# A decoder layer on one core: weight clip as a sign, the last attention position moved forward, the last normalisations moved back

**Trace summary.** How to read it: one execution, slowest core, us unless ns; L and a number is a source line. 1 busy time by engine, 2 the same in 40 slices (tenths; PEclk the granted TensorE clock), 3 DMA queues, 4 the chain that set the end, 5 groups by cost and what they waited for, 6 DMA issues and landing times.

```text
span 197.6 us, 2045 instructions
## 1 busy us (share of the span) xinstructions
PE 158.9 (80%) x605; PEld 82.9 (42%) x605; DVE 176.5 (89%) x202; ACT 148.4 (75%) x225; POOL 136.7 (69%) x134
## 2 busy tenths in 40 slices
PE   7876889999998749969696786579999873979760
PEld 7222345443356324435453242176544432545540
DVE  1598989988999999989999999969999898889993
ACT  6598998468999424999999298762988279789740
POOL 7000059756799698998999999994798254188833
PEclk9999999999999978999999699969999995799996
DMA  5999263131211221211121131122100000001112
GB/s 151 341 418 425 109 210 108 56 97 59 58 60 53 89 71 32 76 56 53 53 53 53 56 94 63 53 67 96 55 0 2 0 0 0 3 0 39 41 50 86
DMA packets 7978, 16.71 MB, mean 85 GB/s; under 512 B 1016, under 2 KB 2304, under 8 KB 7456
## 3 DMA queue, kind: packets, MB, share of 16 engines
q1 hardware_dynamic: 7968, 16.59, 24.7%
HBM read 15.47 MB, written 1.11 MB: 84 GB/s over the span
## 4 chain that ended last, share of the span: by engine, by line
PE 26%; DVE 26%; POOL 24%; issue 12%; ACT 10%; POOLq 0%; DVEq 0%; ACTq 0%
POOL cs L927 12%; PE p_y L322 10%; DVE state L1131 7%; DVE cs L1275 3%; POOL wraw L934 3%; PE p_g L342 3%; ACT decay L650 3%; DVE p_b L1123 3%; DVE hmax L1280 2%; POOL prod L904 2%; DVE delta L1099 2%; POOL prod L910 2%; PE p_b L241 2%; PE p_g L377 2%; DVE decay L1296 2%
## 5 line engine op out<-in xcount | busy, mean ns | idle before, releaser
L927 POOL TENSOR_TENSOR cs<-state,c_ring 128x1024 f32<-128x1024 f32 (+1 forms) x32 | 74.8, 2343 | 35.3 <-DMA c_ring<-bc_dram 22.0
L1131 DVE TENSOR_TENSOR_SCAN state<-decay,p_b 128x1024 f32<-128x1024 f32 x32 | 72.8, 2279 | 1.0 <-ACT decay L650 0.9
L322 PE MATMUL p_y<-cs,ident 128*128 128x512 f32 x128 | 62.9, 617 | 1.6 <-DVE y L1182 1.6
L650 ACT ACTIVATE decay<-delta,a_neg 128x510 f32<-128x510 f32 x64 | 42.3, 711 | 5.1 <-DVE state L1131 5.0
L1123 DVE TENSOR_TENSOR p_b<-du,p_g 128x1024 f32<-128x1024 f32 x32 | 39.1, 1223 | 4.7 <-PE p_g L303 3.3
L322 PEld LDWEIGHTS p_y<-cs,ident 128*128 128x128 f32 x128 | 25.0, 197 | 22.4 <-issue 18.1
L303 PE MATMUL p_g<-bc,sel 96*128 96x512 bf16 x32 | 12.5, 391 | 11.3 <-DVE p_b L1123 10.3
L342 PE MATMUL p_g<-ident,prod 128*128 128x128 f32 x72 | 10.8, 311 | 3.2 <-POOL prod L910 2.3
L342 PEld LDWEIGHTS p_g<-ident,prod 128*128 128x128 f32 x72 | 10.2, 222 | 6.6 <-issue 4.0
L1042 POOL TENSOR_SCALAR wraw<-state 128x1024 bf16<-128x1024 f32 x7 | 7.3, 1046 | 7.3 <-ACT state L831 7.3
L303 PEld LDWEIGHTS p_g<-bc,sel 96*128 96x128 bf16 x32 | 3.2, 99 | 21.9 <-DVE p_b L1123 18.7
(11 more groups left out here) (181 smaller groups left out, 277.7 us busy)
## 6 DMA issues: line engine op xcount, KB each, us to landing
c_ring<-bc_dram SPq DMA_DIRECT2D x32, 256.0 KB, 3.2
xt_sb<-xt SPq DMA_DIRECT2D x2, 512.0 KB, 6.7
x_sb<-x SPq DMA_DIRECT2D x1, 1024.0 KB, 8.7
wraw<-wgate SPq DMA_DIRECT2D x1, 1024.0 KB, 10.7
wraw<-wup SPq DMA_DIRECT2D x1, 1024.0 KB, 12.7
wraw<-wdown SPq DMA_DIRECT2D x1, 1024.0 KB, 14.6
out<-decay SPq DMA_DIRECT2D x8, 128.0 KB, 1.9
wqkv_sb<-wqkv SPq DMA_DIRECT2D x1, 768.0 KB, 5.9
```

What stands on the lines that cost most here:

```text
L322: mm = pe.matmul(p_y[:, cols(h)], ident[:], cs[:, i % CSLOTS, cols(h)], start=(n == 0), stop=(n == DS - 1))
L650: ins = act.activation(decay[:, k, h, :, 1:S], delta[:, h, cols(c)].rearrange("p (b s) -> p b s", b=2)[:, :, 1:S], ACT.Exp, scale=a_neg[:, ...
L927: pool.tensor_tensor(cs[:, k, 0:n * BANK].rearrange("p (h t) -> p h t", h=n), state[:, b, 0:n * BANK].rearrange("p (h t) -> p h t", h=n), ...
L1131: dve.tensor_tensor_scan(state[:, i % STATES, :], decay[:, i % 2].rearrange("p h b s -> p (h b s)"), inj(i), 0.0, ALU.mult, ALU.add).then_ ...
```

**Timings so far.**

| | us |
|---|---|
| median of 3 runs | 199.06 (197.49 to 199.13) |
| profiled execution, its own time | 199.68 |
| its span, first to last instruction | 197.6 |
| VectorE busy | 176.5 (89%), of it scans 72.8, injections 39.1 |
| TensorE busy | 158.9 (80%) |
| ScalarE busy | 148.4 (75%) |
| GpSimd busy | 136.7 (69%), of it products with C 74.8 |
| granted TensorE clock, mean | 0.949 of full |

**Task.**

```python
def reference(x, ctx, ...):
    x = layernorm(x + attention(x))                 # qkv, causal softmax over 4 positions, out projection
    x = layernorm(x + ssm(ctx, z=x))                # conv, softplus(dt), scan, y = (sum C*state + D*u) * silu(z)
    return layernorm(x + ffn(x))

# ssm step, for 256 channels x 16 states
state = state * exp(d_t * A) + (d_t * u_t) * B_t ;  y_t = sum_n state * C_t

def _quant_weight(w):
    scale = mean(abs(w)) + 1e-5
    return clip(round(w / scale), -1, 1), scale
def _quant_act(x):
    s = max(abs(x), axis=-1) / 127 + 1e-5
    return clip(round(x / s), -128, 127), s
def ffn(x): # every product on quantised operands, y * xs * ws; 256 -> 1024 -> 256
    return qlinear(silu(qlinear(x, w_gate)) * qlinear(x, w_up), w_down)
```

**Patch.** Three things. The clip of the rounded weights on GpSimd is dropped, and ScalarE's last pass takes the sign of (value - MAGIC) instead of the value itself. Every step of attention position 3 comes one or two units sooner, each engine on its own, with query-key products cut 2 + 1 + 1 instead of 2 + 2; position 2 uses slots 3 to 5 of `prod` so that position 3 can fill slots 0 to 2 before it is read. At the end VectorE takes all residuals and statistics first and then normalises tiles 4 to 7, and GpSimd normalises tiles 0 to 3 instead of 0 to 2.

```diff
...
 MID = 18
 STATES = 3
 CSLOTS = 3
-VSLOT = (0, 0, 2, 0)
 
 
 def build(nc, xt, x, wqkv, wo, ctxt, inp, par, xproj, dtproj, wgate, wup, wdown, out):
...
         def inj(i):
 
             return p_b[:, (i % 2) * 2 * BANK:(i % 2 + 1) * 2 * BANK]
+
+        vslot = (0, 0, 3, 0)
+
+        pool_tiles = 4
 
         def pair(p):
 
...
 
             for t in range(NT):
 
-                sp.wait_ge(*((s_fin, t + 1) if t < POOL_TILES else (s_fin_dve, t + 1 - POOL_TILES)))
+                sp.wait_ge(*((s_fin, t + 1) if t < pool_tiles else (s_fin_dve, t + 1 - pool_tiles)))
                 sp.dma_start(out[:, t, :], fin[:, t, :]).then_inc(s_out, 16)
             sp.wait_ge(s_out, 16 * NT)
 
...
                     for e in range(2):
                         for m in range(l + 1):
                             mm = pe.matmul(p_x[:, e * 2 * P + tt * P:e * 2 * P + (tt + 1) * P],
-                                           prod[:, VSLOT[l] + m, tt * E + e * P:tt * E + (e + 1) * P], ident[:],
+                                           prod[:, vslot[l] + m, tt * E + e * P:tt * E + (e + 1) * P], ident[:],
                                            start=(m == 0), stop=(m == l))
                 if tiles[-1] == 1:
                     mm.then_inc(s_ot, 1)
...
                     turn_y(1, p_x)
                 if j == 23:
                     d_u(1)
-                if j == 26:
+                if j == 25:
                     pe.wait_ge(s_x2, 2)
                     turn_o(3, (0,))
+                if j == 26:
+                    turn_o(3, (1,))
                 if j == 27:
-                    turn_o(3, (1,))
-                if j == 28:
                     out_proj(3)
                 if j == 30:
                     pe.wait_ge(s_res1, 4)
...
                                bias=magic[:]).then_inc(s_wround, 1)
 
             def weight_out(i):
-                act.wait_ge(s_wclip, i + 1)
-                act.activation(wq[:, i, :], wraw[:, i, :], ACT.Identity, bias=nmagic[:]).then_inc(s_wq, 1)
+                act.wait_ge(s_wround, i + 1)
+                act.activation(wq[:, i, :], wraw[:, i, :], ACT.Sign, bias=nmagic[:]).then_inc(s_wq, 1)
 
             def standardise1(l):
                 act.wait_ge(s_nmr1, (1, 1, 2, 3)[l])
...
                     act.wait_ge(s_res1, 3)
                     stats(x1, 2, 1)
                 if i == 22:
+                    probs(3)
                     act.wait_ge(s_x2, 1)
                     stats(x2, 0, 2)
                     standardise1(2)
                 if i == 23:
                     act.wait_ge(s_x2, 2)
                     stats(x2, 1, 3)
-                    probs(3)
                 if i == 24:
                     standardise2(0)
                     standardise2(1)
                 if i == 26:
                     token_scale(0, 4)
                     ffn_scales(0, 4)
+                if i == 27:
+                    o_out(3)
                 if i == 28:
-                    o_out(3)
                     rounded(0)
                     rounded(1)
-                if i == 30:
+                if i == 29:
                     act.wait_ge(s_res1, 4)
                     stats(x1, 3, 4)
                 if i == 31:
...
                                    c_ring[:, i % RING, :].unsqueeze(1).to_broadcast([P, n, BANK]),
                                    ALU.mult).then_inc(s_cs, 1)
 
-            def weight_clip(i):
-                pool.wait_ge(s_wround, i + 1)
-                pool.tensor_scalar(wraw[:, i, :], wraw[:, i, :], MAGIC + 1.0, MAGIC - 1.0, ALU.min,
-                                   ALU.max).then_inc(s_wclip, 1)
-
             def root(n, lo, k, to, signal):
 
                 some = slice(lo, lo + k)
...
                     centre(1)
                 if i == 7:
                     shares(1)
-                    weighted(flat(VSLOT[1], 2), 1, 0, 2).then_inc(s_pv, 1)
+                    weighted(flat(vslot[1], 2), 1, 0, 2).then_inc(s_pv, 1)
                 if i == 8:
                     pool.wait_ge(s_qk_sb, 4)
                     pool.wait_ge(s_qkv_sb, 6)
-                    query_keys(2, 0, 2, 2)
+                    query_keys(2, 0, 2, 3)
                 if i == 9:
-                    query_keys(2, 2, 1, 4)
+                    query_keys(2, 2, 1, 5)
                 if i == 11:
                     pool.wait_ge(s_soft, 3)
                     pool.tensor_tensor(du[:, :, cols(1)], delta[:, :, cols(1)], u[:, :, cols(1)],
...
                     root(2, 0, 4, nmr, s_nmr1)
                 if i == 13:
                     shares(2)
-                    weighted(flat(VSLOT[2], 2), 2, 0, 2)
+                    weighted(flat(vslot[2], 2), 2, 0, 2)
                 if i == 14:
-                    weighted(flat(VSLOT[2] + 2, 1), 2, 2, 1).then_inc(s_pv, 1)
-                if i in (15, 16, 17):
-                    weight_clip(i - 15)
-                if i == 18:
-                    pool.wait_ge(s_qkp_sb, 4)
+                    weighted(flat(vslot[2] + 2, 1), 2, 2, 1).then_inc(s_pv, 1)
+                if i == 16:
+                    pool.wait_ge(s_qkp_sb, 3)
                     pool.wait_ge(s_ot, 2)
                     query_keys(3, 0, 2, 0)
-                if i == 19:
+                if i == 17:
+                    query_keys(3, 2, 1, 2)
+                if i == 18:
                     pool.wait_ge(s_ot, 3)
-                    query_keys(3, 2, 2, 2)
+                    query_keys(3, 3, 1, 3)
                 if i == 20:
                     root_act(1, 4, 2, nmr, s_nmr1)
-                if i == 21:
                     centre(3)
                 if i == 22:
                     root_act(3, 0, 4, nmr2, s_nmr)
+                    shares(3)
+                    pool.wait_ge(s_qkp_sb, 4)
+                    weighted(flat(vslot[3], 2), 3, 0, 2)
                 if i == 23:
-                    shares(3)
-                    weighted(flat(VSLOT[3], 2), 3, 0, 2)
-                if i == 24:
-                    weighted(flat(VSLOT[3] + 2, 2), 3, 2, 2).then_inc(s_pv, 1)
+                    weighted(flat(vslot[3] + 2, 2), 3, 2, 2).then_inc(s_pv, 1)
                 if i == 28:
                     x_ints(0)
                     x_ints(1)
...
                 pool.wait_ge(s_bn, 2 * t + 2)
                 link(pool.tensor_tensor(vv[:, t:t + 1], mv[:, t, 1:2], eps[:], ALU.add))
                 pool.tensor_tensor(rstd[:, t:t + 1], vv[:, t:t + 1], mhalf[:, 0:1], ALU.pow).then_inc(s_rstd3, 1)
-                if t >= POOL_TILES:
+                if t >= pool_tiles:
                     return
                 pool.wait_ge(s_rstd3, t + 1)
                 pool.tensor_scalar(fin[:, t, :], fin[:, t, :], mv[:, t, 0:1], rstd[:, t:t + 1], ALU.subtract,
...
                     dve.wait_ge(s_x, 16)
                     residual1(0)
                 if i == 10:
-                    score(2, 2, 0, 2, 2)
+                    score(2, 2, 0, 2, 3)
                 if i == 11:
-                    score(3, 2, 2, 1, 4)
+                    score(3, 2, 2, 1, 5)
                     highest(3, 2)
                     residual1(1)
                 if i == 12:
...
                     residual1(2)
                 if i in (20, 21):
                     residual2(i - 20, p_x)
+                if i == 19:
+                    score(4, 3, 0, 2, 0)
                 if i == 20:
-                    score(4, 3, 0, 2, 0)
-                if i == 21:
-                    score(5, 3, 2, 2, 2)
+                    score(6, 3, 2, 2, 2)
                     highest(5, 3)
-                if i == 23:
+                if i == 22:
                     inverse_sum(3)
                 if i == 25:
                     largest_token(0, 4).then_inc(s_xs, 1)
...
                 last_ints(q)
             settle(NT - 4)
             for t in range(NT - 3, NT):
-                normalise(t - 2)
                 settle(t)
-            normalise(NT - 2)
-            normalise(NT - 1)
+            for t in range(pool_tiles, NT):
+                normalise(t)
 
 
 # ---- launch: one core; inputs in the layouts that the engines read ----
```

More of the change, by code:

```diff
@@ L164, in build @@
             sem, ["s_ot", "s_ot_sb", "s_oproj", "s_res1", "s_var", "s_rstd", "s_nmr1", "s_x1", "s_sz"])
-        s_wabs, s_wtot, s_wscale, s_winv, s_wround, s_wclip, s_wq = map(
-            sem, ["s_wabs", "s_wtot", "s_wscale", "s_winv", "s_wround", "s_wclip", "s_wq"])
+        s_wabs, s_wtot, s_wscale, s_winv, s_wround, s_wq = map(
+            sem, ["s_wabs", "s_wtot", "s_wscale", "s_winv", "s_wround", "s_wq"])
         s_brep, s_dbu, s_decay, s_scan, s_cs, s_cs_dve, s_sum = map(
```

**Effect.** Slower: a run takes 1.9% more time than it did.

| | before | after |
|---|---|---|
| median | 198.88 us (197.49 to 199.13, 4 runs) | 201.90 us (201.53 to 203.96, 4 runs) |
| ratio | 1 | 1.019, 95% interval 1.012 to 1.027 |
| the profiled execution, its own time; span | 199.68; 197.6 | 201.77; 199.7 |
| VectorE busy | 176.5 | 176.5 |
| GpSimd busy | 136.7 | 132.1 |

The forecast was 197.4 us, in a range of 195.8 to 199.2. The kernel became 3.0 us slower; that it is slower is clear of the noise, that it is slower by over 2% is not. Some executions are slower as a whole; ratios leave them out, medians count them.

What follows compares the result with a forecast made beforehand. VectorE was taken to bound the kernel where the change acts. The 1.74 us stall stays, 0.7 us is gained before the gating and 0.9 at the end: sum 1.6 us, giving 197.4 us, range 195.8 to 199.2.

Steps and rivals of the forecast that it cites:

- Where VectorE waits: Injection starting at 128.45 us: its B row, now behind TensorE's turn, is needed 3.4 us earlier, supplied only 2.5 earlier.
- The size of the stall: VectorE's wait for late B rows: about 0.4 us at full clock, 2.4 at half; taken as unchanged at 1.74 us.
- the first unit: First of the two units after the moved turn on TensorE: VectorE stall taken as 1.4 us.
- the next: Unit following the first one after the moved turn: VectorE stall taken as 0.3 us.
- the 1.74 us of before: VectorE idle before an injection in the kernel before, its B row late from TensorE; forecast to stay.
- The 0.7 us before the gating: VectorE's idle of 0.74 us before the gating of y: forecast to go, gaining 0.7 us.
- a closed chain: TensorE's work from 129.7 to 155 us, said to start 2.7 us sooner, removing the idle before the gating.
- The tail: Kernel's end: VectorE gives three normalisations of 0.4 us to GpSimd; last moments 1.0 to 1.1 us earlier, gain 0.9.
- the wait of 0.71 us for the last root: VectorE's last normalisation waits 0.71 us for its root at the kernel's end.
- the four stores: Stores at the kernel's end, 0.4 us apart instead of 1.4: may give back 0.2 us.
- The sign: ScalarE's last pass keeps its 2.0 us if the sign needs no table; dropped clips pay nothing by themselves.
- The prediction's way to a slower time: Sign needs its own ScalarE table, 1.28 us a load; scans held some 3 us: 201.2 us; chance of slower 0.07.

**Why the prediction was wrong: one B row sooner, and a half clock behind it.**

The prediction was 197.4 us; the kernel took 201.9, and 202.6 when run again, 1.9% above the kernel before both times. The main cause is the place of the last position's turn on TensorE. It moved ahead of a B row that VectorE wants 3.4 us sooner, while the values it waits for came only 2.3 us sooner, and after the longer wait TensorE ran at half clock. With the turn and projection alone put back one unit (and ScalarE's steps behind them) the kernel took 198.5 us, and with these alone taken one unit early in the kernel before it took 204.8.

1. **Where VectorE waits: right.** The prediction said that the need for the B row comes 3.4 us earlier and the supply only 2.5. The values were forecast for 127.0 us and were ready at 127.94 in an execution that ran 0.72 us late by then, so near 127.2; before, it was 129.54.

2. **The size of the stall: the step that failed.** I took 1.4 us for the first unit and 0.3 for the next, and called that a draw with the 1.74 us of before. Measured were 1.73 and 1.37 us, and 1.96 and 1.12 in a second profile.
   - The first unit was worked out too low. The 1.4 us are the middle of 0.4 at full clock and 2.4 at half, but the numbers beside them give more: 1.74 us of stall at half clock, plus 3.4, less 2.5, is 2.6, and 1.7 less for a turn at full clock is 0.9. With TensorE kept busy by spare matmuls in its wait before the turn the granted clock stayed at 1.00 and the stalls were 1.06 and 0.30 us; the time was 199.35 us.
   - The 0.3 us for the second unit had no reason given. I had the turn alone slowed by the half clock, as in the profile of before. But B row and sum run behind the turn on the same engine: in the kernel after the clock fell late in the turn (2.43 us, of 2.05 at full clock), and the sum of that unit took 2.99 us instead of 1.88. That is most of the second stall.
   - So of 3.10 us of stall 1.36 belong to the place at full clock, and 1.74 to the half clock (0.50 in the record, that is 1.2 of 2.4 GHz) after a wait of 3.3 us.

3. **The stall of before was taken as a constant: also wrong.** After a wait of 2.3 us the clock fell in the profile of the kernel before (turn 3.65 us, stall 1.74). It did not fall in two others with the same order around the turn, the kernel before with only sign and tail changed and that with only the tail changed (same wait, turn 2.02 us, no stall there). After waits of 3.3, 3.4 and 5.8 us it fell in all three profiles that have them, both of the kernel after and that with the turn alone taken early. The half clock costs VectorE the same in either order: 3.10 - 1.36 = 1.74 us in the new, 1.91 - 0.17 = 1.74 in the old. So the place alone costs 1.2 us at either clock, and the place and the half clock together 2.9 against a kernel before whose clock did not fall; the medians differ by 3.0 and 3.7. That the fall comes more often in the new order would explain the larger figure, but with so few profiles it is not shown. The Trainium skill, page "TensorE: Matmul & The Clock Gate", Part 1, says that the number of slow matmuls at a kernel's start differs from run to run of one kernel. The turns of 3.65 and 2.02 us after one and the same wait fit that, though they stand inside a kernel and not at its start.

4. **The 0.7 us before the gating: not gained.** The prediction took TensorE's work from the turn to the gating of y as a closed chain that ends sooner when it starts 2.7 us sooner. The turn started 2.3 us sooner (128.09 less 0.72, against 129.69), yet the idle there was 0.81 us (before 0.74), and 0.76 in the kernel with the turn put back, which has no stall at the turn at all. TensorE had caught up by 144.62 us, where it idled 1.57 us for VectorE. The last B row had to wait there until VectorE freed its place, and from it to the gating TensorE waited for no other engine: 12.5 us in the kernel after, 12.4 in the kernel before and in that with the turn put back. A chain of work that is closed on one engine does not say that starting it sooner ends it sooner, as long as a link of it waits for another engine.

5. **The tail: right in kind, a third of the size.** Three normalisations taken out from between the statistics, and the wait of 0.71 us for the last root, were to give 0.9 us. The wait went, but in the traces the gain is 0.33 us (from the end of the last maximum to the end of the span 10.69 and 10.36 us). Without normalisations between them the last statistics ended 0.69 us earlier, not 1.0 to 1.1: the step from tile to tile shrank from 1.37 to 1.06 us, 0.31 and not 0.4 for each of three, and 0.24 were lost again. The loss is where GpSimd's fourth normalisation, from 190.10 to 191.60 us, lies over VectorE's last two roundings, which took 1.00 us together instead of 0.76. The overlap goes with it in every profile: in all six profiles with the fourth normalisation on GpSimd, that of the tail alone too, the roundings took 1.00 us and the normalisation 1.50, and in both without it the roundings took 0.76 and GpSimd's normalisations 1.23 at most. The Trainium skill, page "SBUF — State Buffer", section "Who interferes with whom", says that GpSimd and VectorE in some of its modes share a pair of ports, and that whoever comes second is blocked for the whole instruction. The trace shows both slowed by about a quarter of a microsecond while they overlap, and neither held back for the whole of the other, so it agrees in that they hinder each other and not in how; that the ports are the reason is argued, not shown. And the four stores, 0.4 us apart, cost 0.3: from the last normalisation's end to the end of the span 2.62 us against 2.31. In the time, the tail alone could not be told from nothing: ratio 1.002 (0.997 to 1.008).

6. **The sign: right.** ScalarE's pass took 1.99 us for 2.00, with no table load beside it, and dropping the clips, 5.7 us of GpSimd, bought nothing by itself. With sign and tail only, the ratio is 0.997 (0.991 to 1.003). The Trainium skill, page "ScalarE activation tables: per-element evaluation and per-set limits", section "What a function is on this engine", says that two functions of one set need no switch and that the instruction costs the same whichever table it reads; the trace agrees. The prediction's way to a slower time, 201.2 us by table loads for the sign, lies near the measured time by chance only: no such load came.

What stays open: the profile after has 0.72 us from an earlier stretch in which TensorE's program is unchanged (half clock from 72 to 79 us instead of 72 to 76). The same stall is in four of eight profiles: 0.82 and 0.55 us in the two of the kernel after, 0.80 with the turn put back, 0.56 in the kernel before with only the tail changed, whose program up to there is that of the kernel before. The other four lack it, that with spare matmuls among them. So it is not put down to the change, but how often it comes in each kernel was not measured.

**What to carry to other kernels.**

When a step that waits is moved earlier on an engine that runs in order, ask what stands behind it and when that is wanted; the values that it waits for must come sooner by as much as that need does, or the engine that bounds the kernel pays. Where the clock may fall in a long wait of TensorE, price everything behind it up to the clock's return at half clock, and not the first operation alone. A stall seen in one profile may be a matter of the clock in that execution: look whether its length comes from the order or from durations that are twice the usual, before it is taken as the baseline.

**What the hardware showed that I had not expected.**

- With the same instructions in front of it, TensorE had a half clock of 3.4 us (from 72 us) in the profile of the kernel before but of 6.8 us in that of the kernel after, by the table in stretches of one microsecond. The longer one made 0.8 us of idle time on VectorE.
- Twelve spare matmuls (eleven recorded, 2.54 us together) in a wait of TensorE before the turn kept the clock at 1.00 and took 1.74 us from VectorE's stalls, though they add work to a busy engine.
- GpSimd's normalisation of 128x256 took 1.23 us, VectorE's 0.38; this was not in my sum.
